# Where the reciprocal deviations of six layer norms are computed: GpSimd's power, or ScalarE's root with a Newton step on VectorE

## The chip, the cores and the metric

The kernel runs on one core of a Trainium2 chip. The core has five engines with a queue each: TensorE (PE in the profile; its weight loads are PEld), VectorE (DVE), ScalarE (ACT), GpSimd (POOL) and SyncE (SP), which here only issues transfers. The engines meet at semaphores. The metric is the device time of one execution in microseconds (us), smaller is better: the median of several runs.

## The reference

Two graph blocks over 50000 nodes of 128 features with 12500 edges, each followed by a layer norm of the sum of input and output. The first block is two graph convolutions with self loops and a sigmoid; the second is four levels of a gated recurrent cell (GRU) whose input is the sum over a node's edges.

```python
def _layernorm(x, axis=-1, eps=1e-05):
    m = jnp.mean(x, axis=axis, keepdims=True)
    v = jnp.var(x, axis=axis, keepdims=True)
    return (x - m) / jnp.sqrt(v + eps)
...
        h = gcn_conv(x, W1, b1, src, dst, n_nodes)
        h = gcn_conv(h, W2, b2, src, dst, n_nodes)
        return jax.nn.sigmoid(h)
...
        for l in range(NUM_LAYERS):
            m = x @ weight[l]
            agg = jax.ops.segment_sum(m[src], dst, num_segments=n_nodes)
            x = _gru_cell(agg, x, w_ih, w_hh, b_ih, b_hh)
        return x + node_embed
...
    x = _layernorm(x + _L0_gnn_ref(x, edge_index, L0_gnn_W1, L0_gnn_b1, L0_gnn_W2, L0_gnn_b2), axis=-1)
    x = _layernorm(x + _L1_gnn_ref(x, edge_index, L1_gnn_weight, L1_gnn_w_ih, L1_gnn_w_hh, L1_gnn_b_ih, L1_gnn_b_hh), axis=-1)
```

## The kernel before

Most nodes receive no edge. The kernel computes all nodes as if they had none (the dense part, about the first 1624 us), and the nodes with edges a second time (the sparse part, the tail), whose rows then overwrite the dense ones.

**The dense part** cuts the nodes into 49 tiles of 1024 (e = 0 to 48; 128 partitions by 8 blocks of 128). Each tile passes four GRU levels. Every engine runs one hand-written loop over steps d. In step d tile d passes levels 1 and 2 and tile d-1 passes levels 3 and 4 (`reset`, `new`, `update` on TensorE; the sigmoids and the tanh on ScalarE; `gates_in`, `moved`, `gated`, `new_state` on VectorE). Within the code these four passes are s = 0 to 3 of a step; `rS`, `zS`, `dS` and `hT` are their gate, update, difference and state tiles. In the same step tile d+1 gets its first norm, tile d+2 its first graph block (`turned`, `first_layer`, `sig`, `u`), and from d = 2 on tile d-2 its second norm's sums. The order on each engine is the order of the code; nothing is rescheduled.

**The norms.** `stats1` and `aggr` on VectorE leave mean and variance of tile d+1 in `agP`. One call of `norms(c)` on GpSimd then makes the scale `rsP` and the shift `nmP` of pair c = d+1: that is the first norm of tile c and, from c = 4 on, the second norm of tile c-4 beside it (16 columns in place of 8). It is four instructions, helper `rstd`, lines 626 to 631: add epsilon, negate the mean, raise to the power -1/2, multiply. ScalarE's `norm1(c, 0)` and `norm1(c, 1)` (line 1238, tile `xn`) apply it: they wait on the semaphore `nmr_ready_P`, and stand in step d right behind `turned(d+2)` and the gate `reset(d, 2)`. Behind `norm1(c, 0)` on ScalarE come `staged(d, 1)` and the sigmoid `zS` of pass 2; TensorE's next group, `new(d, 3)`, waits for that sigmoid.

**GpSimd's other work** stands in the same queue: 392 transfers with gathered or scattered rows (`transfers`, helper lines 620 and 663), 21 to a step. Five of them are issued ahead of `norms(d + 1)` in a step and 16 behind it:

```python
            for d in range(D + 2):
                k, n, m = hop2(d + 3, 0), hop2(d + 2, 0), hop2(d + 1, 0)
                at = START + d * EACH
                transfers(at, at + AHEAD)
                if m:
                    second_rows(m, 7, JC)
                if d + 1 < D:
                    norms(d + 1)
                transfers(at + AHEAD, at + EACH)
```

From step 7 to step 20 (but for step 13) the loops also carry the first hop of the edges (`messages`, `own_rows`, `segment`), which uses the gathered rows.

**ScalarE's tables.** Sigmoid and tanh come from one set of tables, the root from another. Where the code changes from one to the other, a table load (ACT_TABLE_LOAD) stands in ScalarE's queue. The kernel before uses the root once at the start (line 1307) and for the norms of the tail (`deviations`, line 1456, with VectorE's `last_scale`, lines 1942 to 1948).

Of the kernel before, what the change touches and what calls it, by code (L numbers as in the profile page):

```python
# [5 lines left out]
def gcn_resnorm_ggnn_resnorm(  # L6
# [18 lines left out]
    ALU = mybir.AluOpType  # L25
    ACT = mybir.ActivationFunctionType
# [5 lines left out]
    P = 128  # L32
    EPS = 1e-5
    JD = 8
    DW = P * JD
    D = -(-N // DW)
# [80 lines left out]
    def hop2(d, part):  # L117

        i, at = divmod(d - H2 - part, 2)
        return i if at == 0 and 0 <= i < NC else None  # L120

    ctx = ExitStack()
    with ctx:
        def sb(name, shape, dt=f32):
            return ctx.enter_context(nc.sbuf_tensor(name, shape, dt))

        def sem(name):
            return ctx.enter_context(nc.semaphore(name))
# [125 lines left out]
        agP, rsP, nmP = sb("agP", [P, 2 * JD, 2]), sb("rsP", [P, 2 * JD]), sb("nmP", [P, 2 * JD])  # L254
        agG, rsG, nmG = sb("agG", [P, JD, 2]), sb("rsG", [P, JD]), sb("nmG", [P, JD])
        ln1 = Norm("1", agP[:, 0:JD, :], rsP[:, 0:JD], nmP[:, 0:JD])
        ln2 = Norm("2", agP[:, JD:2 * JD, :], rsP[:, JD:2 * JD], nmP[:, JD:2 * JD])
        lnG = Norm("G", agG[:, :, :], rsG[:, :], nmG[:, :])
        eps_P, rstd_P, nmr_P = sem("eps_ready_P"), sem("rstd_ready_P"), sem("nmr_ready_P")
        eps_G, rstd_G, nmr_G = sem("eps_ready_G"), sem("rstd_ready_G"), sem("nmr_ready_G")  # L260

        BE = []
# [65 lines left out]
        xn_ready = sem("xn_ready")  # L328
# [8 lines left out]
        o_ready = sem("o_ready")  # L337
# [279 lines left out]
        def _(pool):  # L617
# [98 lines left out]
# [4 lines that stand above are left out]
                transfers(at, at + AHEAD)  # L720
                if m:
                    second_rows(m, 7, JC)
                if d + 1 < D:
                    norms(d + 1)
                transfers(at + AHEAD, at + EACH)
                if m == 0:
                    second_rows(m, 0, JC)
                if k:
                    second_rows(k, 0, 2)
                if n:  # L730
                    second_rows(n, 4, 6)
                if k:
                    second_rows(k, 2, 4)
                if n:
                    second_rows(n, 6, 7)
                i = hop2(d, 1)
                if i is not None:
                    norm_of_group(i)
# [15 lines left out]
            for l in range(LEVELS):  # L754
# [9 lines left out]
                for g in range(NG):  # L764
                    n = l * NG + g
# [412 lines left out]
        def _(act):  # L1178
# [46 lines left out]
            def own_rows(i, part):  # L1225
# [2 lines left out]
                    act.wait_ge(xddT_filled, max(i - 1, 0))  # L1228
                scaled_rows(xddA[i % 2], xdA[i % 2], lambda t: recrow[:, t, 1:2], i, xdd_ready, part)

            def norm1(e, part):
                if part == 0:
                    act.wait_ge(nmr_P, e + 1)
                    if e:
                        act.wait_ge(st_xn, 16 * e)
                        act.wait_ge(x1_filled, e)
                for j in range(part * 4, part * 4 + 4):
                    ins = nc.scalar.activation(xn[:, j, :], z1[:, j, :], ACT.Identity,  # L1238
                                               scale=ln1.rs[:, j:j + 1], bias=ln1.nm[:, j:j + 1])
                if part == 1:  # L1240
                    ins.then_inc(xn_ready, 1)
# [70 lines left out]
            for d in range(KEPT + 1):  # L1312
# [33 lines left out]
                    update(d, 1)  # L1346


                if d + 2 < D:
                    turned(d + 2)  # L1350
                if even:
# [144 lines left out]
        def _(dve):  # L1496
            V = nc.vector
            steps = [0]

            def chain(ins):  # L1500

                steps[0] += 1
                ins.then_inc(s_chain, 1)
                dve.wait_ge(s_chain, steps[0])
# [31 lines left out]
            def aggr(ln, n, count, normed, before):  # L1536
                dve.wait_ge(ln.stats, n + 1)
                if n:
                    dve.wait_ge(normed, before)
                for j in range(count):  # L1540
                    ins = V.bn_aggr(ln.ag[:, j, :], ln.st[:, j, :])  # L1541
                ins.then_inc(ln.aggr, 1)

            def u(e):
                dve.wait_ge(sb_filled, e + 1)
# [136 lines left out]
            def zD_rows(i):  # L1682
                dve.wait_ge(zD_filled, i + 1)
                if i:
                    dve.wait_ge(st_zD, 16 * i)
                for j in range(blocks_c(i)):
                    t = i * JC + j
                    ins = V.scalar_tensor_tensor(out=zD[:, j, :], in0=MG[:, j * P:(j + 1) * P], scalar=dinvD[:, t:t + 1],
                                                 in1=c_bc[:, :], op0=ALU.mult, op1=ALU.add)
                ins.then_inc(zD_left, 1)  # L1690
# [56 lines left out]
            for d in range(KEPT + 1):  # L1747
# [20 lines left out]
                    moved(d, 0)  # L1768
                if d + 1 < D:
                    aggr(ln1, d + 1, JD, nmr_P, d + 1)  # L1770
                if even:
                    gated(d, 0)

# [26 lines left out]
                    second_sum(j)  # L1800
                if k is not None:
                    zD_rows(k)
                if 2 <= d < KEPT + 2:
                    aggr(ln2, d - 2, JD, nmr_P, d + 2)
                if even:
# [146 lines left out]
            for q, (l, g) in enumerate(ORDER):  # L1952
                a, w, n, h = q % 2, width(q), DENSE + q, state(q)
# [3 lines left out]
                                       in1=rE[a][:, 0:w], op0=ALU.add, op1=ALU.mult).then_inc(t_ready, 1)  # L1957
# [50 lines left out]
```

## Time and profile before

| | |
|---|---|
| time, median of 3 runs | 2434.63 us (2434.26 to 2435.15) |
| the profiled execution | 2434.22 us, of which the span in the trace is 2432.3 us |
| TensorE busy | 91% of the span |
| VectorE busy | 82% |
| ScalarE busy | 68% |
| GpSimd busy | 56%, in the first quarter of the span 70 to 80% |
| TensorE's mean granted clock | 0.971 of full speed |

The profile is one execution recorded by the hardware. The shares of the whole span hide that the stages differ: GpSimd is nearly idle in the second half and full in the first quarter. What a step of the dense part is worth has to be read in that step, from what each engine waited for.

### The profile page before, as it was taken

The numbers are of one execution on the slowest core, as the hardware profiler recorded it, in microseconds if no ns is written. First come the engines' busy times: TensorE is split into PE (matmuls) and PEld (weight loads), VectorE is DVE, ScalarE is ACT, GpSimd is POOL, SyncE is SP. The second block draws the span as 40 slices with busy tenths as digits, with TensorE's granted clock in tenths as the row PEclk, the third lists the DMA queues.
The fourth block names the chain that finished last, engine by engine and source line by source line (L and its number), as shares of the span: only waits on it lengthen the run. The fifth ranks groups of instructions, "written<-read, shape, count | busy, mean of one in ns | idle before, by whom it ended". The sixth has DMA issues, their size and how long they took to land. (4 is left out here: it accounts for less than half of the span.)

```text
span 2432.3 us, 28668 instructions
## 1 busy us (share of the span) xinstructions
PE 2204.3 (91%) x8302; PEld 1194.5 (49%) x8302; DVE 2003.0 (82%) x3988; ACT 1665.4 (68%) x2549; POOL 1369.9 (56%) x1237
## 2 busy tenths in 40 slices
PE   5888999989999999999998989979999999988991
PEld 3444555545555555555554545544545545544440
DVE  4666789978899999999998888868787787789992
ACT  4566787877887888888887878755445445456662
POOL 4878888878861444444443332227627637457656
PEclk8999999999999999999999999989999999999995
DMA  4223445535454444444443333233323333353321
GB/s 140 80 88 128 158 146 181 169 129 165 155 162 135 157 144 153 152 156 155 156 155 139 134 139 135 106 121 96 87 81 106 87 88 111 93 163 107 93 73 43
DMA packets 220717, 307.94 MB, mean 127 GB/s; under 512 B 29476, under 2 KB 157210, under 8 KB 220306
## 3 DMA queue, kind: packets, MB, share of 16 engines
q1 hardware_dynamic: 187842, 255.66, 31.0%
q0 software_dynamic: 31360, 50.38, 8.3%
q8 instruction: 68, 1.11, 0.2%
q14 instruction: 87, 0.71, 0.1%
q10 hardware_dynamic: 1360, 0.07, 0.0%
HBM read 126.92 MB, written 180.36 MB: 126 GB/s over the span
## 5 line engine op out<-in xcount | busy, mean ns | idle before, releaser
L813 PE MATMUL pU<-hT,whT 128*128 128x512 f32 x1608 | 763.7, 609 | 70.4 <-ACT zS L1180 60.0
L813 PEld LDWEIGHTS pU<-hT,whT 128*128 128x128 f32 x1608 | 290.0, 193 | 378.0 <-issue 319.7
L1180 ACT ACTIVATE rS<-pU,brz 128x1024 f32<-128x1024 f32 (+2 forms) x309 | 289.1, 936 | 169.1 <-PE pU L1151 93.3
L1180 ACT ACTIVATE zS<-pU,brz 128x1024 f32<-128x1024 f32 (+2 forms) x309 | 286.4, 927 | 42.0 <-PE pU L813 27.4
L1559 DVE SCALAR_TENSOR_TENSOR rS<-pU,b,rS 128x1024 f32<-128x1024 f32 x183 | 233.3, 1275 | 61.9 <-ACT rS L1180 33.0
L626 POOL TENSOR_SCALAR rsP<-agP 128x16 f32<-128x16 f32 (+1 forms) x49 | 44.5, 907 | 412.5 <-DVE agP L1541 365.5
L813 PE MATMUL pU<-x1T,whT 128*128 128x512 f32 x588 | 272.5, 593 | 0.0
L1476 ACT ACTIVATE rS<-rS,b 128x512 f32<-128x512 f32 (+1 forms) x126 | 90.2, 715 | 238.9 <-DVE rS L1961 193.4
L1575 DVE TENSOR_TENSOR dS<-dS,zS 128x1024 f32<-128x1024 f32 x183 | 223.0, 1218 | 22.4 <-ACT zS L1180 7.6
L1568 DVE TENSOR_TENSOR dS<-hT,rS 128x1024 f32<-128x1024 f32 x134 | 163.4, 1219 | 94.6 <-ACT rS L1193 93.9
L1193 ACT ACTIVATE rS<-rS,b 128x1024 f32<-128x1024 f32 x183 | 209.3, 1144 | 40.8 <-DVE rS L1559 39.3
L1586 DVE TENSOR_TENSOR hT<-dS,rS 128x1024 f32<-128x1024 f32 x183 | 223.3, 1220 | 3.4
L795 PEld LDWEIGHTS pM<-ident,hT 128*128 128x128 f32 x1464 | 168.1, 142 | 115.1 <-issue 68.8
L1238 ACT ACTIVATE xn<-z,nmP,rsP 128x128 f32<-128x128 f32 x392 | 160.7, 483 | 82.8 <-POOL nmP L631 82.8
L795 PE MATMUL pM<-ident,hT 128*128 128x128 f32 x1464 | 194.3, 276 | 23.3 <-ACT xT L1209 13.0
L1254 ACT ACTIVATE stg<-pM 128x1024 f32<-128x1024 f32 x147 | 149.1, 1014 | 86.2 <-PE pM L795 85.5
L1956 DVE SCALAR_TENSOR_TENSOR rS<-pU,b,rS 128x512 f32<-128x512 f32 (+1 forms) x126 | 93.0, 738 | 92.0 <-PE pU L1158 85.1
L629 POOL TENSOR_TENSOR rsP<-rsP,mhalf 128x16 f32<-128x16 f32 (+1 forms) x49 | 143.8, 2936 | 0.0
L813 PEld LDWEIGHTS pU<-x1T,whT 128*128 128x128 f32 x588 | 102.4, 190 | 83.2 <-issue 83.2
L620 POOL DMA_INDIRECT hE<-in_x_dram,dstI x98 | 115.1, 1174 | 36.9 <-issue 28.8
L620 POOL DMA_INDIRECT hE<-in_x_dram,srcI x98 | 117.7, 1201 | 29.8 <-issue 29.8
L663 POOL DMA_INDIRECT rec<-recrow,scatI x98 | 110.2, 1124 | 33.0 <-issue 30.4
(238 smaller groups left out, 4452.7 us busy)
## 6 DMA issues: line engine op xcount, KB each, us to landing
tx<-stg SPq DMA_DIRECT2D x147, 512.0 KB, 2.8
xr<-in_x_dram SPq DMA_DIRECT2D x49, 512.0 KB, 3.7
tx<-xn SPq DMA_DIRECT2D x49, 512.0 KB, 3.0
xf<-tx SPq DMA_DIRECT2D x36, 512.0 KB, 4.6
out_dram<-vO SPq DMA_DIRECT2D x36, 512.0 KB, 5.5
tx<-stg SPq DMA_DIRECT2D x72, 256.0 KB, 2.2
xr<-tx SPq DMA_DIRECT2D x26, 256.0 KB, 2.8
xd_d<-hE SPq DMA_DIRECT2D x12, 512.0 KB, 5.6
```

What stands on the lines that cost most here:

```text
L620: nc.gpsimd.indirect_dma_start(out=buf[:, to + j, :], out_offset=None, in_=table, in_offset=bass.IndirectOffsetOnAxis(ap=ix[:, t + j:t + j ...
L629: nc.gpsimd.tensor_tensor(rs[:, c0:c1], rs[:, c0:c1], mhalf[:, c0:c1], ALU.pow).then_inc(rstd_ready, 1)
L795: ins = nc.tensor.transpose(to[:, j * P:(j + 1) * P], cols[:, j * P:(j + 1) * P], ident[:, :])
L813: ins = nc.tensor.matmul(to[:, b * 512:(b + 1) * 512], whT[:, c * P:(c + 1) * P], h[:, b * 512:(b + 1) * 512], start=True, stop=True)
L1180: return nc.scalar.activation(to, of, ACT.Sigmoid, bias=bias)
L1193: nc.scalar.activation(rS[a][:, :], rS[a][:, :], ACT.Tanh, bias=b3[:, 0, 2:3]).then_inc(tanh_ready, 1)
L1238: ins = nc.scalar.activation(xn[:, j, :], z1[:, j, :], ACT.Identity, scale=ln1.rs[:, j:j + 1], bias=ln1.nm[:, j:j + 1])
L1254: nc.scalar.activation(flat(stg[n % 2][:, :, :]), MU[:, :], ACT.Identity).then_inc(e_ready[k - 1], 1)
L1559: V.scalar_tensor_tensor(out=rS[n % 2][:, :], in0=U[1 - n % 2][:, :], scalar=b3[:, 1, 2:3], in1=rS[n % 2][:, :], op0=ALU.add, op1=ALU.mult ...
L1568: V.tensor_tensor(dS[:, :], (x1T if k == 0 else hT[e % 2])[:, :], rS[n % 2][:, :], ALU.subtract).then_inc(diff_ready, 1)
L1575: V.tensor_tensor(dS[:, :], dS[:, :], zS[n % 2][:, :], ALU.mult).then_inc(gated_ready, 1)
L1586: V.tensor_tensor(hT[e % 2][:, :], dS[:, :], rS[n % 2][:, :], ALU.add).then_inc(h_ready, 1)
```

## The change

Pairs c = 1 to 6 (steps d = 0 to 5) no longer call `norms(c)` on GpSimd. VectorE adds epsilon to the variances in `agP` itself (`variances_P`, right behind `aggr`), ScalarE takes the root (`deviations_P`, between `update(d, 1)` and `turned(d + 2)`), and VectorE turns the root into a reciprocal, refines it with one Newton step and makes `nmP` (`scales_P`, behind `new_state(d, 1)`, ahead of the second norm's `aggr` and of `gates_in(d, 2)`). Pair 0 and pairs 7 to 48 are as before.

```diff
+        BY_TABLE = range(1, 7)
+        sdP = sb("sdP", [P, 2 * JD])
+        sd_P = sem("sd_ready_P")
...
-                if d + 1 < D:
+                if d + 1 < D and d + 1 not in BY_TABLE:
                     norms(d + 1)
...
+            def deviations_P(c):
+                act.wait_ge(eps_P, c + 1)
+                act.wait_ge(nmr_P, c)
+                n = columns_P(c)
+                nc.scalar.activation(sdP[:, 0:n], agP[:, 0:n, 1], ACT.Sqrt).then_inc(sd_P, 1)
...
+                if d + 1 in BY_TABLE:
+                    deviations_P(d + 1)
                 if d + 2 < D:
                     turned(d + 2)
...
+                V.tensor_scalar(agP[:, 0:n, 1], agP[:, 0:n, 1], EPS, None, ALU.add).then_inc(eps_P, 1)
...
+                rs, of = rsP[:, 0:n], sdP[:, 0:n]
+                chain(V.reciprocal(rs, of))
+                chain(V.tensor_tensor(of, rs, rs, ALU.mult))
+                chain(V.tensor_tensor(of, of, agP[:, 0:n, 1], ALU.mult))
+                chain(V.tensor_scalar(of, of, -0.5, 1.5, ALU.mult, ALU.add))
+                V.tensor_tensor(rs, rs, of, ALU.mult).then_inc(rstd_P, 1)
+                dve.wait_ge(rstd_P, c + 1)
+                V.scalar_tensor_tensor(out=nmP[:, 0:n], in0=agP[:, 0:n, 0], scalar=-1.0, in1=rs,
+                                       op0=ALU.mult, op1=ALU.mult).then_inc(nmr_P, 1)
...
+                if d + 1 in BY_TABLE:
+                    variances_P(d + 1)
                 if even:
                     gated(d, 0)
...
+                if d + 1 in BY_TABLE:
+                    scales_P(d + 1)
```

ScalarE's queue in step 1, from the update gate of pass 1 to the first half of the norm. Names: `zS` and `rS` are gates, `xT` the turned input, `xn` the normed tile. Before:

```order
L1180 ACTIVATE zS<-pU,brz 128x1024 [waits z_filled]
L1205 ACTIVATE xT<-pM 128x1024 [waits sb_filled,xt_filled]
L1180 ACTIVATE rS<-pU,brz 128x1024 [waits h_ready,r_filled]
L1238 ACTIVATE xn<-z,nmP,rsP 128x128 [waits x1_filled,st_xn,nmr_ready_P]
L1238 ACTIVATE xn<-z,nmP,rsP 128x128 x3
```

And now:

```order
L1184 ACTIVATE zS<-pU,brz 128x1024 [waits z_filled]
L1242 ACT_TABLE_LOAD [waits nmr_ready_P]
L1242 ACTIVATE sdP<-agP 128x8 [waits eps_ready_P]
L1209 ACTIVATE xT<-pM 128x1024 [waits sb_filled,xt_filled]
L1184 ACT_TABLE_LOAD [waits h_ready]
L1184 ACTIVATE rS<-pU,brz 128x1024 [waits r_filled]
L1251 ACTIVATE xn<-z,nmP,rsP 128x128 [waits x1_filled,st_xn,nmr_ready_P]
L1251 ACTIVATE xn<-z,nmP,rsP 128x128 x3
```

Two table loads and the root have come in ahead of `rS`; the first load stands ahead of the wait for the variances.

VectorE's queue in step 1, from the new state of pass 0 to `gates_in` of pass 2. Before:

```order
L1586 TENSOR_TENSOR hT<-dS,rS 128x1024 [waits gated_ready]
L1568 TENSOR_TENSOR dS<-hT,rS 128x1024 [waits h_ready,tanh_ready]
L1575 TENSOR_TENSOR dS<-dS,zS 128x1024 [waits diff_ready,z_ready]
L1586 TENSOR_TENSOR hT<-dS,rS 128x1024 [waits t2_filled,gated_ready]
L1559 SCALAR_TENSOR_TENSOR rS<-pU,b,rS 128x1024 [waits n_filled,r_ready]
```

And now:

```order
L1626 TENSOR_TENSOR hT<-dS,rS 128x1024 [waits gated_ready]
L1608 TENSOR_TENSOR dS<-hT,rS 128x1024 [waits h_ready,tanh_ready]
L1615 TENSOR_TENSOR dS<-dS,zS 128x1024 [waits diff_ready,z_ready]
L1626 TENSOR_TENSOR hT<-dS,rS 128x1024 [waits t2_filled,gated_ready]
L1575 RECIPROCAL rsP<-sdP 128x8 [waits xn_ready,sd_ready_P]
L1576 TENSOR_TENSOR sdP<-rsP 128x8 [waits s_chain]
L1577 TENSOR_TENSOR sdP<-sdP,agP 128x8 [waits s_chain]
L1578 TENSOR_SCALAR sdP<-sdP 128x8 [waits s_chain]
L1579 TENSOR_TENSOR rsP<-rsP,sdP 128x8 [waits s_chain]
L1581 SCALAR_TENSOR_TENSOR nmP<-agP,rsP 128x8 [waits rstd_ready_P]
L1599 SCALAR_TENSOR_TENSOR rS<-pU,b,rS 128x1024 [waits n_filled,r_ready]
```

Six small instructions, each waiting for the one ahead of it, now stand between the new state and the next gate.

GpSimd's queue at the place of pair 1's norm, among the scatters (`rec`). Before:

```order
L663 DMA rec<-recrow,scatI 50000x2 [waits s_recsc0]
L626 TENSOR_SCALAR rsP<-agP 128x8 [waits xn_ready,aggr_ready_1]
L627 TENSOR_SCALAR nmP<-agP 128x8
L629 TENSOR_TENSOR rsP<-rsP,mhalf 128x8 [waits eps_ready_P]
L631 TENSOR_TENSOR nmP<-nmP,rsP 128x8 [waits rstd_ready_P]
L663 DMA rec<-recrow,scatI 50000x2 x6
```

And now:

```order
L667 DMA rec<-recrow,scatI 50000x2 [waits s_recsc0]
L667 DMA rec<-recrow,scatI 50000x2 x6
L667 DMA rec<-recrow,scatI 50000x2 [waits s_recsc1]
L667 DMA rec<-recrow,scatI 50000x2 x6
L667 DMA rec<-recrow,scatI 50000x2 [waits s_recsc0]
```

The norm's four instructions and their waits for VectorE and ScalarE are gone; the same holds at the places of pairs 2 to 6, and the next norm in the queue is that of pair 7.

## Rows read from the trace of the kernel before

**Rows 1.** The page, busy tenths of the span in 40 slices, GpSimd's line.

```profile
POOL 4878888878861444444443332227627637457656
```

**Rows 2.** Waits from 60 to 300 us: who <- for whom: total, times, longest us.

```profile
ACT xn L1238 <- POOL nmP L631: 28.0, 6, 6.7
...
PE pU L813 <- ACT zS L1180: 28.8, 6, 6.7
```

**Rows 3.** Timeline of GpSimd, step 1: start us, us, instruction [idle before <-releaser].

```profile
83.89 0.25 POOL L626 TENSOR_SCALAR rsP<-agP 128x8 f32<-128x8 f32 x1
...
86.18 0.20 POOL L631 TENSOR_TENSOR nmP<-nmP,rsP 128x8 f32<-128x8 f32 x1
```

**Rows 4.** Timeline of ScalarE, the norms' first halves in steps 1, 3 and 6.

```profile
86.42 1.65 ACT L1238 ACTIVATE xn<-z,nmP,rsP 128x128 f32<-128x128 f32 x4 [6.74 <-POOL nmP L631]
...
158.06 1.65 ACT L1238 ACTIVATE xn<-z,nmP,rsP 128x128 f32<-128x128 f32 x4 [5.43 <-POOL nmP L631]
...
265.53 1.65 ACT L1238 ACTIVATE xn<-z,nmP,rsP 128x128 f32<-128x128 f32 x4 [4.05 <-POOL nmP L631]
```

**Rows 5.** Stretches of pairs 1 to 6's norms on GpSimd: first stretch and sum.

```profile
core 0: us, POOL busy (x), PEclk, DMA share, GB/s
50.88:53.67 2.79, 2.36 (x5) 0.56 0.01 0
...
sum 27.31, POOL 25.04; mean POOL 4.17
```

**Rows 6.** Timeline of ScalarE around the roots at the start and in the tail.

```profile
28.29 0.28 ACT L1307 ACTIVATE isd<-degD 128x98 f32<-128x98 f32 x1
28.92 3.18 ACT L1238 ACTIVATE xn<-z,nmP,rsP 128x128 f32<-128x128 f32 x8 [0.35 <-POOL nmP L631]
...
1663.94 1.28 ACT L1456 ACT_TABLE_LOAD   x1
1665.23 0.22 ACT L1456 ACTIVATE sdE<-agE 128x16 f32<-128x16 f32 x1
1665.47 1.28 ACT L1180 ACT_TABLE_LOAD   x1
```

**Rows 7.** Timeline of VectorE in the tail: epsilon, first and last of the reciprocal chain.

```profile
1660.48 0.17 DVE L1933 TENSOR_SCALAR agE<-agE 128x16 f32<-128x16 f32 x1
...
1665.48 0.25 DVE L1942 RECIPROCAL rsE<-sdE 128x16 f32<-128x16 f32 x1 [0.15 <-ACT sdE L1456]
...
1666.61 0.17 DVE L1948 SCALAR_TENSOR_TENSOR nmE<-agE,rsE 128x16 f32<-128x16 f32 x1
```

**Rows 8.** Timeline of ScalarE, the gate ahead of the norm in step 0.

```profile
52.62 1.12 ACT L1180 ACTIVATE rS<-pU,brz 128x1024 f32<-128x1024 f32 x1 [7.14 <-PE pU L813]
```

**Rows 9.** Timeline of VectorE, the new states of pass 1 in steps 1 and 3.

```profile
79.17 1.23 DVE L1586 TENSOR_TENSOR hT<-dS,rS 128x1024 f32<-128x1024 f32 x1
...
153.48 1.22 DVE L1586 TENSOR_TENSOR hT<-dS,rS 128x1024 f32<-128x1024 f32 x1
```

**Rows 10.** Timeline of TensorE, `new(d, 3)` in steps 1, 5 and 7; a gate in step 38.

```profile
90.11 3.75 PE L813 MATMUL pU<-hT,whT 128*128 128x512 f32 x4 [6.69 <-ACT zS L1180]
...
232.96 2.48 PE L813 MATMUL pU<-hT,whT 128*128 128x512 f32 x4 [2.57 <-ACT zS L1180]
...
308.20 1.96 PE L813 MATMUL pU<-hT,whT 128*128 128x512 f32 x4 [0.94 <-ACT zS L1180]
...
1333.02 5.40 PE L813 MATMUL pU<-hT,whT 128*128 128x512 f32 x8 [1.92 <-ACT zS L1180]
```

**Rows 11.** Timeline of step 6: VectorE's sums of pair 7, GpSimd's start on it.

```profile
253.05 0.64 DVE L1541 BATCH_NORM_AGGREGATE agP<-st 128x2 f32<-128x6 f32 x8
...
259.25 0.68 POOL L626 TENSOR_SCALAR rsP<-agP 128x16 f32<-128x16 f32 x1
```

**Rows 12.** Waits of GpSimd from 300 to 745 us; ScalarE's norm in step 8.

```profile
POOL hE L620 <- ACT hE L1215: 6.3, 1, 6.3
...
341.62 1.65 ACT L1238 ACTIVATE xn<-z,nmP,rsP 128x128 f32<-128x128 f32 x4 [2.01 <-POOL nmP L631]
```

More of the change, by code:

```diff
@@ L1229, in own_rows, with columns_P @@
                 scaled_rows(xddA[i % 2], xdA[i % 2], lambda t: recrow[:, t, 1:2], i, xdd_ready, part)
+            def columns_P(c):
+                return 2 * JD if c >= 4 else JD
+            def deviations_P(c):
[3 more added lines that the diff above has]
+                nc.scalar.activation(sdP[:, 0:n], agP[:, 0:n, 1], ACT.Sqrt).then_inc(sd_P, 1)
             def norm1(e, part):
@@ L1542, in aggr, with variances_P, scales_P @@
                 ins.then_inc(ln.aggr, 1)
+            def variances_P(c):
+                dve.wait_ge(ln1.aggr, c + 1)
+                if c >= 4:
+                    dve.wait_ge(ln2.aggr, c - 3)
+                n = 2 * JD if c >= 4 else JD
+                V.tensor_scalar(agP[:, 0:n, 1], agP[:, 0:n, 1], EPS, None, ALU.add).then_inc(eps_P, 1)
+            def scales_P(c):
+                dve.wait_ge(sd_P, c)
+                dve.wait_ge(xn_ready, c)
+                if c >= 5:
+                    dve.wait_ge(o_ready, c - 4)
+                n = 2 * JD if c >= 4 else JD
+                rs, of = rsP[:, 0:n], sdP[:, 0:n]
[7 more added lines that the diff above has]
+                                       op0=ALU.mult, op1=ALU.mult).then_inc(nmr_P, 1)
             def u(e):
```

## The prediction

> **What bounds the kernel now.** I read the slices of the page first. GpSimd is 70 to 80% busy in nine of the first ten of 40 slices, some 600 us, and seldom again [rows 1]. It has 21 transfers and a norm in every step, so I ask who waits for it there. In the list of waits from 60 to 300 us (steps 1 to 6) ScalarE waits six times for GpSimd's `nmP`, 28.0 us in all, and TensorE six times, 28.8 us, for the sigmoid `zS` that stands behind that norm on ScalarE [rows 2]: one stall, seen on two engines. The timeline shows why GpSimd is late. Its four instructions for a pair take 2.5 us in step 1, but nothing idle is marked before the first of them: GpSimd came straight from a transfer [rows 3]. So the norm waits behind transfers, not for its sums. ScalarE's waits are 6.74 us in step 1, 5.43 in step 3, 4.05 in step 6 [rows 4]; in steps 1 to 5, which the change reaches, they sum to 28.0 - 4.05 = 23.9 us. The four of steps 2 to 5 make 23.9 - 6.74 = 17.2.
>
> From step 7 to step 18 GpSimd goes from transfer to norm to transfer without a pause but one (6.3 us, when its gathers wait for ScalarE), and ScalarE still waits some 2 us for it in a step [rows 12]. There GpSimd sets the pace of all engines. This splits the question: what the other engines gain in steps 0 to 5, and how far ahead GpSimd itself is when its transfers become the pace.
>
> **GpSimd.** The change takes six norms out of its queue. The stretches from the transfer before to the transfer behind, less a usual pause, sum to 27.3 us [rows 5]. Nothing else leaves or enters that queue; its 141 transfers between pairs 0 and 7 only come earlier.
>
> **ScalarE, per step.** Added: a table load, the root, and a load back ahead of the gate `rS`. From the tail, where the same three stand together: 1.28 + 0.22 + 1.28 = 2.78 us, with 0.01 to 0.02 between them [rows 6]. The root's set serves the copies too: at the start ScalarE went from the root to `xn` without a load [rows 6]; so `turned`, which is such a copy, costs no third load. The first load stands ahead of the wait for the variances, and in steps 1 to 5 the epsilon is done by then, since VectorE adds it ahead of `gated(d, 0)`. Behind the root wait `turned` (later by 1.5 us, with TensorE's `back` behind it) and `rS` (by 2.8, with TensorE's `update` and `new` behind it). TensorE has room: in step 1 it stood 6.69 us before `new(d, 3)` [rows 10].
>
> The Trainium skill ("ScalarE: Activation LUTs", section "What ACT_TABLE_LOAD costs") gives a switch 1283 ns for the load, as the rows have it, and 1380 ns for a drain besides, 2.66 us together. No row here shows such a drain as idle time.
>
> **VectorE, per step.** The epsilon is an instruction of 0.17 us that starts after `aggr` has ended and not under its end: 0.2 us, and I count it in full since VectorE has hardly a pause in that half of a step. The chain of six runs in the tail from 1665.48 to 1666.78: 1.30 us [rows 7], with 16 columns; 1.33 from the end of the instruction before. What waits behind it on VectorE, the second norm's `aggr` and `gates_in(d, 2)`, needs TensorE's `new(d, 2)`, which comes later still; that hides it there. But `norm1` now waits for it.
>
> **When the norm can start.** Count from the time at which ScalarE would have been free for it before. In step 1 that is 86.42 - 6.74 = 79.68. ScalarE now gets there 2.8 us later. VectorE's new state ends at 80.40 [rows 9], 0.7 after 79.68, and plus 0.2 and 1.33 its scales are there 2.25 us after it. The later one counts: 2.8. In step 3 ScalarE was free at 158.06 - 5.43 = 152.63 [rows 4] and the new state ends at 154.70 [rows 9]: 2.07 + 0.2 + 1.33 = 3.6 us, so VectorE ends last. The same 2.07 us stands in all four steps 2 to 5. Gain: step 1, 6.74 - 2.8 = 3.9; steps 2 to 5, 17.2 - 4 x 3.6 = 2.8. In step 0 ScalarE stood 7.14 us before its gate [rows 8], which hides both loads; the 0.2 of the epsilon stays. Together **6.5 us** by the end of step 5.
>
> **TensorE's clock.** After the stall the four matmuls of `new(d, 3)` take 3.75 us in step 1 and 2.48 in step 5, against 1.96 in step 7, where the gap before was 0.94 us [rows 10]: half the clock after long gaps, full after a short one. Over steps 1 to 5 these groups (3.75 the slowest, 2.48 the fastest of five) and the eight transposes behind each lose some 9.5 us, and the norm's chain runs through them. With the change the gap before `new(d, 3)` shrinks to about 1 us, but gaps of some 1.5 us (for `turned`) and 1.3 (for `rS`) open ahead of it. So the clock gives back between 0 and 9.5 us; no row has three such gaps in line, and I take the middle, 4.8.
>
> **From step 6 on.** Pair 7's sums ended at 253.05 + 0.64 = 253.69, and GpSimd started on them at 259.25, 5.6 us late [rows 11]. With 27.3 us less to do it now waits for the sums instead. So when it goes on to its transfers it is ahead of before by the other engines' gain plus 5.6. The others catch up: the waits of 4.05 us in step 6 and about 2 in step 8 are no longer needed. Then GpSimd's transfers set the pace as before, all shifted by one amount, and the tail follows it. The gain is 6.5 + 5.6 + (0 to 9.5) = **12.1 to 21.6 us**, in the middle 16.9; it stays under the 27.3 us that GpSimd saves, so GpSimd's slack is 5.7 us or more. From the profiled execution's 2434.22 us: 2417.3. The median lies 0.4 us higher: **2417.5 us**.
>
> **Rivals.**
> *Given back in GpSimd's stretch.* If the 141 transfers, which now run against a busier VectorE, are slower by more than the slack, GpSimd reaches pair 7 late and the others wait for it again. At 27 us lost (0.2 us a transfer) nothing is left: 2434. Between: 2423 to 2434. For it: GpSimd sets the pace later on. Against: the same transfers come in the same mix, and the slack.
> *A table switch costs more than its row.* With 1.38 us more for each of two loads ScalarE is free 5.5 us after the old point in place of 2.8; in step 1 that is 2.8 us lost, and in steps 2 to 5, where VectorE's 3.6 hid part, 1.9 each: 10.4 us. Gain 1.7 to 11.2: 2423 to 2433. This is what the rule of the Trainium skill named above would make of it; against it stand the rows of the tail, where the root follows the load at once and the gate its own.
> *Slower: the clock falls before `update` and `new`.* If the first of the new gaps already halves the clock, the eight matmuls behind it, which the norm's sigmoid waits for, go at half speed too. A gate's eight took 5.40 us after a gap of 1.92 [rows 10], 1.5 us more than twice the 1.96 of four; at half the clock throughout, 3.7 us more. Five times 3.7 is 18.5 us, against a gain of 12.1 without any help of the clock: 2441. It turns slower from 2.4 us a step on.
> *The change does not do what it says* is ruled out by the order of the queues: only pairs 0 and 7 to 48 are left on GpSimd.
>
> **How the numbers follow.** The forecast's mechanism 73% (2410 to 2424 with a little for the rest), a larger gain up to GpSimd's 27 us 2%, given back 11%, dearer switch 8%, slower by the clock 6%. About 0.2%, 4.9 us, is what a measurement of this kernel can tell from no change: faster means under 2429.8. To it go 73 + 2, half of the given-back (5) and 5 of the switch: 85%. Within 0.2%: 9%. Slower: 6%. The range takes in most of the given-back case and of the dearer switch: 2409 to 2429.
>
> **What would show it.** In the new profile ScalarE's waits for GpSimd's `nmP` are gone up to step 6, with short ones for VectorE's `nmP` (0.5 to 1 us) in steps 2 to 5; the loads are 12 of 1.28 us, with no idle time behind them; TensorE's gap before `new(d, 3)` is about 1 us; GpSimd waits for VectorE's sums at pair 7; in step 8 ScalarE waits some 2 us for GpSimd, as before. If the switch is dearer, the gap between load and root shows it; if the clock falls, `update` and `new` take over 4 us. I am wrong if GpSimd shows no wait at pair 7.

## The result, and the profile after

The changed kernel takes **2417.34 us** (median of 4 runs, 2416.05 to 2419.22), the kernel before beside it 2434.89 (4 runs, 2434.26 to 2435.79): a ratio of 0.9927, 95% interval 0.9912 to 0.9943, so 17.5 us less. The prediction said 2417.5. The profiled execution took 2417.45 us, with a span of 2415.6 against 2432.3 before and a mean granted TensorE clock of 0.975 of full against 0.971. In the code after, the lines around the change stand 4 to 44 lines further down.

GpSimd's line of the page, busy tenths in 40 slices, where [rows 1] have that of before:

```profile
POOL 3776788878851444444442333237527647457656
```

The second to fifth slice fell from 8 7 8 8 to 7 7 6 7; the six behind them, where GpSimd's transfers set the pace, read 8 8 8 7 8 8 in both. In the second half both lines read 2 to 7, so GpSimd is not nearly idle there, as was said of the time before; only the first quarter is full. The waits from 60 to 300 us (waiting instruction <- releaser: total, times, longest us) stand against [rows 2]:

```profile
POOL rsP L630 <- DVE agP L1556: 14.6, 1, 14.6
...
PE pM L799 <- ACT xT L1209: 7.4, 5, 1.5
...
PE pU L817 <- ACT rS L1184: 6.7, 5, 1.3
...
ACT xn L1251 <- DVE nmP L1581: 2.7, 4, 0.7
...
ACT xn L1251 <- POOL nmP L635: 1.1, 1, 1.1
```

ScalarE's six waits for GpSimd, 28.0 us, have become four short ones for VectorE's scales, 2.7 us, and one of 1.1 for GpSimd in step 7, which before had too (behind the end of that window). TensorE's 28.8 us behind that norm have become five gaps of 1.5 us ahead of `back` and five of 1.3 ahead of `update`. GpSimd, which had come 5.6 us late to pair 7, now waits 14.6 us there for VectorE's sums.

Step 3 shows the chain of the change. ScalarE's timeline (start us, length us, instruction, idle before in brackets), where [rows 4] have the norm of before:

```profile
148.03 1.28 ACT L1242 ACT_TABLE_LOAD   x1
149.32 0.22 ACT L1242 ACTIVATE sdP<-agP 128x16 f32<-128x16 f32 x1
149.45 1.01 ACT L1209 ACTIVATE xT<-pM 128x1024 f32<-128x1024 f32 x1
150.47 1.28 ACT L1184 ACT_TABLE_LOAD   x1
151.77 1.11 ACT L1184 ACTIVATE rS<-pU,brz 128x1024 f32<-128x1024 f32 x1
153.54 1.65 ACT L1251 ACTIVATE xn<-z,nmP,rsP 128x128 f32<-128x128 f32 x4 [0.66 <-DVE nmP L1581]
...
156.64 1.11 ACT L1184 ACTIVATE zS<-pU,brz 128x1024 f32<-128x1024 f32 x1 [0.55 <-PE pU L817]
```

The root follows its load by 0.01 us, the copy `xT` runs with the root's set, and the gate follows its load by 0.02. No idle time stands between them. VectorE's timeline beside it ([rows 7, 9] before):

```profile
151.00 1.23 DVE L1626 TENSOR_TENSOR hT<-dS,rS 128x1024 f32<-128x1024 f32 x1
152.14 0.25 DVE L1575 RECIPROCAL rsP<-sdP 128x16 f32<-128x16 f32 x1
...
153.33 0.17 DVE L1581 SCALAR_TENSOR_TENSOR nmP<-agP,rsP 128x16 f32<-128x16 f32 x1
```

The new state ends at 152.23 and the scales are there at 153.50, 1.27 us later; ScalarE was free at 152.88. So VectorE ends later than ScalarE, as it was to in steps 2 to 5. But `zS`, two instructions on, then waits 0.55 us for TensorE, and that ends last in this step. TensorE in steps 1 and 3, against [rows 10]:

```profile
84.75 1.09 PE L799 MATMUL pM<-ident,hT 128*128 128x128 f32 x8 [1.50 <-ACT xT L1209]
...
87.18 5.49 PE L817 MATMUL pU<-hT,whT 128*128 128x512 f32 x12 [1.33 <-ACT rS L1184]
...
152.93 7.10 PE L817 MATMUL pU<-hT,whT 128*128 128x512 f32 x12 [1.33 <-ACT rS L1184]
```

`update` and `new` are one group of twelve matmuls now, since the stall between them is gone. At full clock (granted 1.00 over it) it takes 5.49 us in step 1. After the same two gaps it takes 7.10 in step 3, at a granted 0.75: part of it ran at half the clock. In the second trace of the same kernel (`again`, below) it takes 8.39 in step 2:

```profile
118.95 8.39 PE L817 MATMUL pU<-hT,whT 128*128 128x512 f32 x12 [1.33 <-ACT rS L1184]
```

How the gain builds up can be read from ScalarE's first copy of layer 1's rows (`x1T<-pM`, line 1260): a step's time here is from the start of that copy to its start in the next step. Summed from the first gate `zS` of step 0:

| step | before, us | after, us | gained |
|---|---|---|---|
| 0 (from the first `zS`) | 17.56 | 17.79 | -0.2 |
| 1 | 35.08 | 29.08 | 6.0 |
| 2 | 34.76 | 33.54 | 1.2 |
| 3 | 36.90 | 33.84 | 3.1 |
| 4 | 37.10 | 33.85 | 3.3 |
| 5 | 33.36 | 33.01 | 0.4 |
| 6 | 38.74 | 31.31 | 7.4 |
| 7 | 36.02 | 36.03 | 0.0 |
| 0 to 7 | 269.52 | 248.45 | 21.1 |

From step 8 on the steps are alike (37.13 us in both). But the first `zS` itself came at 42.42 us before and at 46.70 after, 4.3 us later, ahead of any instruction that the change touches. 21.1 - 4.3 = 16.8 us is what the two profiled executions differ by.

### The profile page after: what moved, and what is told of

Same layout as the page of the kernel before. It is cut to its first block and busy times, and to the rows that moved or that the text cites. A ratio compares the mean times of both kernels' runs of the same rounds, so it can differ in the third digit from the quotient of the medians.

```text
span 2415.6 us, 28711 instructions
## 1 busy us (share of the span) xinstructions
PE 2197.9 (91%) x8302; PEld 1191.0 (49%) x8302; DVE 2011.6 (83%) x4030; ACT 1682.6 (70%) x2567; POOL 1338.8 (55%) x1213
## 3 DMA queue, kind: packets, MB, share of 16 engines
q8 instruction: 68, 1.11, 0.2%
## 5 line engine op out<-in xcount | busy, mean ns | idle before, releaser
L817 PE MATMUL pU<-hT,whT 128*128 128x512 f32 x1608 | 758.8, 606 | 49.8 <-ACT zS L1184 32.8
L1184 ACT ACTIVATE zS<-pU,brz 128x1024 f32<-128x1024 f32 (+2 forms) x309 | 286.5, 927 | 43.2 <-PE pU L817 28.6
L624 POOL DMA_INDIRECT hE<-in_x_dram,dstI x98 | 115.0, 1173 | 37.1 <-issue 28.8
L624 POOL DMA_INDIRECT recS<-rec,srcI x98 | 110.1, 1124 | 29.1 <-issue 29.1
```

What stands on the lines that cost most here:

```text
L624: nc.gpsimd.indirect_dma_start(out=buf[:, to + j, :], out_offset=None, in_=table, in_offset=bass.IndirectOffsetOnAxis(ap=ix[:, t + j:t + j ...
L817: ins = nc.tensor.matmul(to[:, b * 512:(b + 1) * 512], whT[:, c * P:(c + 1) * P], h[:, b * 512:(b + 1) * 512], start=True, stop=True)
L1184: return nc.scalar.activation(to, of, ACT.Sigmoid, bias=bias)
```

## The experiments

Each is the changed kernel with the edit shown, unless said otherwise. Times are medians; ratios are to the kernel before measured beside it, with the 95% interval. Line numbers in rows are those of that kernel.

### Two repeats: is the later start part of the change?

> The changed kernel once more, for the spread of its runs and of its start. In the first trace the time up to the first update gate of step 0 was 4.3 us longer than in the trace of before (46.70 against 42.42 us), ahead of any changed instruction. If that is chance, this trace starts elsewhere, between 42 and 47 us, and the runs spread over some 4 us around 2417. If the changed program always starts later, the gate stands at 46 to 47 us again.

> The kernel before, unchanged, for a second profile of its start. In the profile of before the first gate of step 0 starts at 42.4 us; in the nine profiles of the changed kernel and its variants at 46.0 to 47.3, ahead of any changed instruction. Theory that the start differs by chance from execution to execution: this profile shows 44 to 48 us. Rival, that the change itself delays the start (by its longer programs on VectorE and ScalarE, for instance): it shows 42 to 43 us again. Time in either case as before, 2433 to 2437.

The changed kernel again: 2417.0 us, ratio 0.9922 (0.9905 to 0.9939), first `zS` at 46.23 us. The kernel before again: 2434.0, ratio 0.9995 (0.9985 to 1.0004), first `zS` at 44.12. So the start of before moves by 1.7 us between two executions, and those of the changed kernel and its variants lie between 44.7 and 47.3: chance explains a part. Another part is the clock under `first_layer`, TensorE's four matmuls ahead of the gate; from before_again and from the changed kernel:

```profile
36.07 1.98 PE L807 MATMUL pM<-xT,W 128*128 128x512 f32 x4 [1.11 <-ACT x1T L1247]
```

```profile
37.04 3.59 PE L811 MATMUL pM<-xT,W 128*128 128x512 f32 x4 [1.11 <-ACT x1T L1260]
```

They run at a granted 1.00 in both profiles of before (1.98 us) and at about half (0.52 in the one shown) in all twelve of the changed kernel and its variants (3.4 to 3.8 us), after the same gap of 1.11 us. TensorE had stood 1.6 and 1.9 us ahead of the transposes before it in the two profiles of before, and 1.9 to 3.1 us in the twelve; whether that is the reason no run shows. What puts the clock down there stays open; it costs some 1.6 us of the gain. Where `first_layer` starts overlaps (34.37 and 36.07 us in before, 34.24 to 37.40 in the twelve), so there no more than chance is shown.

### GpSimd's slack: filling the emptied places

GpSimd gets four instructions of the same kind, on scratch columns that nobody reads, in the places of pairs 1 to 3 (filler3) or 1 to 6 (filler6); their semaphores are left out here:

```
+ nc.gpsimd.tensor_scalar(fillR[:, 0:n], mhalf[:, 0:n], 1.5, None, ALU.add)
+ nc.gpsimd.tensor_scalar(fillN[:, 0:n], mhalf[:, 0:n], -1.0, None, ALU.mult)
+ nc.gpsimd.tensor_tensor(fillR[:, 0:n], fillR[:, 0:n], mhalf[:, 0:n], ALU.pow)
+ nc.gpsimd.tensor_tensor(fillN[:, 0:n], fillN[:, 0:n], fillR[:, 0:n], ALU.mult)
```

> The changed kernel with GpSimd doing norms of the same shapes on constants, nobody waiting for them, at the places of pairs 1 to 3 (some 10.7 us by the old rows). Theory: GpSimd has 14.6 us to spare at pair 7, so nothing changes: 2416 to 2419 us, and its wait at pair 7 falls from 14.6 to about 4 us. Rival (GpSimd's freed time counts one for one, since its transfers set the pace): 2428 us.

> The same filling at the places of all six pairs (some 27 us). The norms of pairs 1 to 6 still come from VectorE. Theory: GpSimd reaches pair 7 some 27 - 14.6 = 12.7 us later than in the changed kernel, the others wait for it there, and most of the gain is given back: 2428 to 2432 us, with a wait of ScalarE for GpSimd in step 6 of 8 us or more. Rival (what counts is that nobody waits in steps 1 to 5): 2417 us.

filler3: 2416.88 us, ratio 0.9919 (0.9903 to 0.9936), the same as the changed kernel. GpSimd's timeline at pair 7:

```profile
246.36 1.15 POOL L631 TENSOR_SCALAR rsP<-agP 128x16 f32<-128x16 f32 x1 [3.52 <-DVE agP L1570]
```

Its wait fell from 14.6 to 3.5 us, and nothing else happened: that much of its saving is slack. filler6: 2427.92, ratio 0.9968 (0.9955 to 0.998), 10.6 us given back. GpSimd comes to pair 7 at 256.19 without a wait, and ScalarE's norm waits again:

```profile
260.05 1.65 ACT L1265 ACTIVATE xn<-z,nmP,rsP 128x128 f32<-128x128 f32 x4 [8.16 <-POOL nmP L636]
```

That is 26.7 us later than it comes there in the changed kernel (244.09 - 14.56 = 229.53), nearly the 27.3 of the norms. The filling itself is 18.8 of it; most of the rest is in the 141 transfers between pairs 0 and 7, which are busy for 158.9 us here, for 152.7 in the changed kernel and for 158.1 before. They got shorter with the norms gone, which the prediction did not have, and what makes them so no run shows. Of the 26.7 us the first 14.6 only use up the wait; 12.1 are left, and 10.6 came off the gain. Against the kernel before, GpSimd comes to pair 7 29.7 us earlier in the changed one (259.25 to 229.53), and of these 15.2 count.

### Half of the change

```
- BY_TABLE = range(1, 7)
+ BY_TABLE = range(1, 4)      # first3; range(4, 7) in last3
```

In last3 and in alternate below, the count that VectorE waits for follows the list.

> Only pairs 1 to 3 by the root; 4 to 6 back on GpSimd. Theory: the others gain some 10 us in steps 1 to 3, GpSimd is freed of 10.7 us and stood 7 us behind the sums at pair 4, so it does not wait there and its freed time is the bound: 10.7 us, 2424 us, with ScalarE waiting for GpSimd again from step 3 on. Rival (a share of the whole gain by pairs): 2426 us. Rival (waits of steps 1 and 2 avoided, less the added work): 7 us, 2428 us.

> Only pairs 4 to 6 by the root; 1 to 3 stay on GpSimd. Theory: the others gain what steps 3 to 5 gained in the changed kernel, some 6.8 us, and GpSimd, freed of 16.6 us, waits for the sums at pair 7 and is 6.8 + 5.6 = 12.4 us ahead there: 2422 to 2423 us. Rival (GpSimd's freed time counts): 2418 us. Rival (only the waits avoided): 2428 us.

first3 (pairs 4 to 6 back on GpSimd): 2421.71 us, ratio 0.9941 (0.9925 to 0.9958), some 2 us better than expected. GpSimd never waits for the sums. The first norm that is given back, pair 4's in step 3, still comes in time: GpSimd ends it at 148.13, ScalarE takes it at 149.86 without a wait, and the step lasts 29.27 us, where the changed kernel with its root has 33.84. From step 4 on ScalarE waits again:

```profile
149.86 1.64 ACT L1251 ACTIVATE xn<-z,nmP,rsP 128x128 f32<-128x128 f32 x4
...
184.66 1.65 ACT L1251 ACTIVATE xn<-z,nmP,rsP 128x128 f32<-128x128 f32 x4 [5.43 <-POOL nmP L635]
```

last3 (pairs 1 to 3 back): 2422.36, ratio 0.9952 (0.9936 to 0.9969), as expected; GpSimd waits 8.61 us at pair 7. The halves gain 14.0 and 11.6 us over the kernel before beside them (2435.74 and 2433.96), the whole 17.5, or 18.7 in the repeat: they overlap. With last3 GpSimd waits at pair 7 already, so what the first three pairs relieve it of only lengthens that wait; what they add must come through the other engines.

### What ScalarE's loads and VectorE's chain cost

No loads: a copy in place of the root, so that no table changes; the scales are then made of the variance itself.

```
- nc.scalar.activation(sdP[:, 0:n], agP[:, 0:n, 1], ACT.Sqrt)
+ nc.scalar.activation(sdP[:, 0:n], agP[:, 0:n, 1], ACT.Identity)
```

> Leaves out the root: ScalarE copies the variance instead, which needs no table load; all other instructions stay, the scales are wrong. Theory: the loads cost ScalarE 2.6 us a step but VectorE's chain ends later in steps 2 to 5, so only step 1 gains some 0.5 us, and TensorE's two new gaps of 1.5 and 1.3 us go, which gives back what its clock still loses (up to 2.3 us): 2414 to 2417 us. Rival (the loads are the price of the change): 5 x 2.6 = 13 us faster, 2404 us.

2420.8 us, ratio 0.9945 (0.9929 to 0.9962): 3.5 us **slower** than the changed kernel with twelve loads less, and a miss. The fastest of its four runs, 2419.6, is slower than all eight of the changed kernel (2414.0 to 2419.2). ScalarE's norm and TensorE's `new(d, 3)` in step 3:

```profile
154.58 1.65 ACT L1251 ACTIVATE xn<-z,nmP,rsP 128x128 f32<-128x128 f32 x4 [3.39 <-DVE nmP L1581]
```

```profile
158.28 3.75 PE L817 MATMUL pU<-hT,whT 128*128 128x512 f32 x4 [3.33 <-ACT zS L1184]
```

VectorE's chain ends last anyway, so the loads only moved ScalarE's idle time: 3.39 us in one piece ahead of the norm in place of 0.66. TensorE gets the same, one gap of 3.3 us in place of 1.5 and 1.3, and after it the four matmuls go at half the clock (3.75 us at a granted 0.50, as in [rows 10] after 6.69 us idle; 2.95 to 3.52 us in steps 2, 4 and 5). Steps 2 to 5 take 34.55, 35.62, 35.10 and 34.69 us against 33.54, 33.84, 33.85 and 33.01, or 35.12, 33.00, 35.20 and 32.99 in the repeat. Step 1, which keeps its clock, gets shorter by 0.6 (28.51).

Two switches more: a sigmoid's table and the root's are loaded once more ahead of each root, with a column each.

```
+ nc.scalar.activation(table[:, :], mhalf[:, 0:1], ACT.Sqrt, scale=-2.0)
+ nc.scalar.activation(table2[:, :], mhalf[:, 0:1], ACT.Sigmoid)
```

> Two more table loads a step: a root and a sigmoid on a constant column ahead of each root, some 3.0 us. Theory: ScalarE gets to the norm 5.8 us after the old point, so it ends last in every step: step 1 loses 3.0 us, steps 2 to 5 some 2.2 each, 11.8 us together and up to 5 more by TensorE's clock: 2429 to 2434 us. If each load also held a hidden drain of 1.4 us, 13 us more: over 2440 us. Rival (ScalarE has room): 2417 us.

2438.79 us, ratio 1.0019 (1.001 to 1.0029), and 21.4 us above the changed kernel (19.4 between the profiled executions): more than expected, and short of the 2440 of the hidden drain, so that the lines have to decide. ScalarE's timeline in step 3:

```profile
154.46 1.28 ACT L1241 ACT_TABLE_LOAD   x1
155.75 0.20 ACT L1241 ACTIVATE table<-mhalf 128x1 f32<-128x1 f32 x1
155.96 1.28 ACT L1242 ACT_TABLE_LOAD   x1
157.25 0.20 ACT L1242 ACTIVATE table<-mhalf 128x1 f32<-128x1 f32 x1
157.46 1.28 ACT L1245 ACT_TABLE_LOAD   x1
158.75 0.22 ACT L1245 ACTIVATE sdP<-agP 128x16 f32<-128x16 f32 x1
```

A load and its small activation take 1.50 us from start to start in steps 1 to 5, with 0.01 us between: 3.0 us a step, 15.0 together. Those steps are 18.4 us longer (32.96, 36.82, 37.18, 37.36, 37.45). The 3.4 above the loads are clock: the twelve matmuls of `update` and `new` take that much longer in the five steps together (36.2 us against 32.8). TensorE's gap ahead of `back` has grown to 4.5 us, and what follows it runs at half the clock:

```profile
159.94 1.97 PE L800 MATMUL pM<-ident,hT 128*128 128x128 f32 x8 [4.51 <-ACT xT L1210]
```

No Newton step: VectorE takes the reciprocal of the root alone.

```
- chain(V.reciprocal(rs, of))
- chain(V.tensor_tensor(of, rs, rs, ALU.mult))
- chain(V.tensor_tensor(of, of, agP[:, 0:n, 1], ALU.mult))
- chain(V.tensor_scalar(of, of, -0.5, 1.5, ALU.mult, ALU.add))
- V.tensor_tensor(rs, rs, of, ALU.mult).then_inc(rstd_P, 1)
+ V.reciprocal(rs, of).then_inc(rstd_P, 1)
```

> Leaves out the Newton step (four of VectorE's six small instructions); the scales are the plain reciprocal of the root. Theory: VectorE's chain shrinks by some 0.8 us, and since it ends last in steps 2 to 5 by about that much, 4 x 0.7 = 2.8 us come off: 2414 to 2415 us, and ScalarE's waits for nmP of 0.65 us in steps 2 to 5 are gone. Rival (hidden behind TensorE): 2417 us.

2417.4 us, ratio 0.9936 (0.992 to 0.9953): no difference from the changed kernel, where 2 to 3 us were expected; a miss. Two to three us are no more than the spread of the runs (2414.96 to 2419.85), so the steps have to tell. ScalarE's waits for VectorE's `nmP` are gone. Steps 1 to 5 take 29.08, 33.90, 33.84, 33.84 and 32.36 us: only step 5, at full clock in both, got 0.65 us. TensorE in step 3 shows why the others did not:

```profile
153.72 7.11 PE L817 MATMUL pU<-hT,whT 128*128 128x512 f32 x12 [1.33 <-ACT rS L1184]
```

The twelve matmuls behind the gap for the table load take 7.11 us, as in the changed kernel. They end last, and `zS` waits for them, so the norm may come 0.65 us earlier for nothing. Where the clock falls, the chain on VectorE is hidden.

### Further along: more pairs by the root, or a lighter split

alternate: the same replacement for pairs 8, 10, 12, 15 and 17 besides.

```
- BY_TABLE = range(1, 7)
+ BY_TABLE = (1, 2, 3, 4, 5, 6, 8, 10, 12, 15, 17)
```

> The changed kernel with pairs 8, 10, 12, 15 and 17 also taken by ScalarE's root and VectorE's chain. Theory that the replacement's price is set by the later of ScalarE (two loads and the root, 2.8 us behind its free point) and VectorE (new state plus 0.2 plus 1.33): in these steps VectorE's new state ends some 4.5 us behind ScalarE's free point, so the norm would start about 6 us behind it in place of 2 us with GpSimd: 4 us lost in each of five steps, of which GpSimd's relief of some 4 us gives back part in the next step: 2418 to 2428, slower than the changed kernel. Rival, that relief of GpSimd counts in full in its stretch because all else has slack: five times 4 us faster, 2397 to 2405.

2444.92 us, ratio 1.004 (1.0025 to 1.0054): 27.6 us above the changed kernel, and far outside what either theory gave. The step before pair 8's norm, ScalarE and then VectorE:

```profile
285.85 1.28 ACT L1184 ACT_TABLE_LOAD   x1
...
288.16 1.27 ACT L1219 ACTIVATE hE<-hE,recS 128x128 f32<-128x128 f32 x4
294.03 1.65 ACT L1251 ACTIVATE xn<-z,nmP,rsP 128x128 f32<-128x128 f32 x4 [4.61 <-DVE nmP L1581]
```

```profile
289.50 1.23 DVE L1626 TENSOR_TENSOR hT<-dS,rS 128x1024 f32<-128x1024 f32 x1
290.64 2.15 DVE L1728 SCALAR_TENSOR_TENSOR zD<-pG,recrow,c_bc 128x128 f32<-128x128 f32 x8
292.71 0.24 DVE L1575 RECIPROCAL rsP<-sdP 128x16 f32<-128x16 f32 x1
```

ScalarE is free at 289.42, 2.8 us later for its root and loads, and then waits 4.61 for the scales: 7.4 us in place of the 6 that I had worked out. In these steps VectorE has a product for the edges (`zD`, 2.1 us) between the new state and the chain; I had left it out. The five steps concerned take 44.0 to 44.9 us where the changed kernel has 36.0 to 40.4: 35 us lost. TensorE's clock has a share in that: its mean over the first of these steps is 0.92. Little comes back: 6.7 us in step 13. GpSimd, relieved, waits up to 17.7 us for VectorE's sums and up to 11.6 for ScalarE's edge rows, and the steps between still take 37.04 us.

split: the changed kernel, and in pairs 7 to 19 VectorE adds the epsilon and negates the mean, so that GpSimd has two of the four instructions left.

```
+ SPLIT = range(7, 20)
  ...
+ V.tensor_scalar(nmP[:, 0:n], agP[:, 0:n, 0], -1.0, None, ALU.mult)
+ V.tensor_scalar(agP[:, 0:n, 1], agP[:, 0:n, 1], EPS, None, ALU.add).then_inc(eps_P, 1)
  ...
+ nc.gpsimd.tensor_tensor(rsP[:, 0:n], agP[:, 0:n, 1], mhalf[:, 0:n], ALU.pow).then_inc(rstd_P, 1)
+ nc.gpsimd.tensor_tensor(nmP[:, 0:n], nmP[:, 0:n], rsP[:, 0:n], ALU.mult).then_inc(nmr_P, 1)
```

> For pairs 7 to 19 VectorE adds the epsilon and negates the means, right behind its sums, and GpSimd keeps the power and the multiply: two of its four instructions leave it, 1.5 to 3.7 us a step by their rows, some 1.85 as a rule. Theory that GpSimd's transfers set the pace of all engines from step 7 to 18: each of some ten steps gets shorter by what leaves GpSimd until ScalarE or VectorE ends last, ScalarE's wait of about 2 us a step goes, and the total falls by 10 to 20 us more, to 2398 to 2407. Rival, that the stretch is set by another engine or by transfers whose pace is DMA's: the total stays within 3 us of the changed kernel's, 2414 to 2420, and GpSimd gets idle time in steps 7 to 18 instead.

**2404.25 us**, ratio 0.9868 (0.9852 to 0.9885): 13.1 us under the changed kernel and 31 under the one before, the best of all. The waits from 300 to 745 us, of the changed kernel and then of split:

```profile
ACT xn L1251 <- POOL nmP L635: 27.2, 11, 4.3
```

```profile
POOL rsP L650 <- DVE agP L1577: 22.1, 9, 4.7
...
ACT xn L1259 <- POOL nmP L652: 2.8, 1, 2.8
```

ScalarE's waits for GpSimd are gone but one, and GpSimd waits for VectorE's sums. So GpSimd did set the pace there. But a steady step falls only from 37.13 to 36.65 us, by 0.5 of the 2.0 that ScalarE had waited. Busy time in that step of split (us from and to, length, then each engine's busy time and count, granted clock, DMA share, GB/s):

```profile
core 0: us, PE busy (x) PEld busy (x) DVE busy (x) ACT busy (x) POOL busy (x), PEclk, DMA share, GB/s
369.14:405.79 36.65, 35.46 (x158) 20.55 (x157) 33.72 (x64) 30.34 (x52) 27.86 (x24) 1.00 0.54 168
```

TensorE is busy for 35.46 us of the 36.65, which leaves room for little more. Half of the gain is one place, step 13, which takes 32.39 us in place of 38.81; the changed kernel's waits for GpSimd were longest around it (3.2, 4.3 and 3.7 us).

split_all, the edit against split: no root on ScalarE for these norms; pairs 1 to 6 are split too.

```
- BY_TABLE = range(1, 7)
+ BY_TABLE = ()
- SPLIT = range(7, 20)
+ SPLIT = range(1, 20)
```

> The lighter edit in place of this one: pairs 1 to 6 too are split (VectorE adds the epsilon and negates the means, GpSimd keeps power and multiply), and ScalarE has no root and no table loads there. GpSimd then keeps 17.0 us of power and 1.3 of multiply of its 27.3 for these pairs, 8 to 9 us leave it. Theory that what counts in steps 1 to 6 is GpSimd's lateness: as with six filled places, where 18.8 us of filling cost 10.6, it is late again from step 2 or 3 on, ScalarE waits for it, and the total is 8 to 14 us over that of the kernel with split pairs 7 to 19 and roots for 1 to 6: 2412 to 2418. Rival, that the first 8 us of relief bring nearly all: 2402 to 2408, and the root on ScalarE with its loads is not worth its place.

2410.57 us, ratio 0.9899 (0.9883 to 0.9916), 6.3 us above split: between the two theories, 1.4 under the first. ScalarE's waits from 60 to 300 us:

```profile
ACT xn L1259 <- POOL nmP L652: 16.8, 6, 4.0
```

With two instructions less in each place ScalarE still waits six times, 16.8 us of the 28.0 [rows 2]. So in pairs 1 to 6 the root is worth about 6 us over the lighter edit (7.5 by the ratios), for two table loads a step.

## Why the prediction was right, point by point

**GpSimd late because of its transfers, and 5.6 us late at pair 7.** It held. Emptied of six norms, GpSimd started on pair 7 at 244.09 us after waiting for the sums:

```profile
244.09 1.15 POOL L630 TENSOR_SCALAR rsP<-agP 128x16 f32<-128x16 f32 x1 [14.56 <-DVE agP L1556]
```

Before it was 259.25 [rows 11]: 15.2 us earlier, or 19.4 counted from the first `zS`. Only the six places changed in its queue, and filling them takes most of the gain back (filler6).

**ScalarE's 2.78 us a step.** Right to 0.1 (2.72 in step 3): twelve loads of 1.28 and six roots of 0.2, in steps 1 to 5 with 0.01 to 0.02 between. The Trainium skill ("ScalarE: Activation LUTs", section "What ACT_TABLE_LOAD costs") adds a drain of 1380 ns to a switch. The rows of this case do not show it: not in the ten loads of steps 1 to 5, and not in two_switches, where three in line come 1.50 us apart with their activations. By that page the ten extra switches of steps 1 to 5 there, with their activations of 0.2, would be an estimated 28.6 us (10 x (2.66 + 0.2)); they cost 15.0 by the rows and 18.4 by the steps' times. The rival of the dearer switch falls.

**VectorE's chain of 1.33 us and 0.2 of epsilon.** Right: 1.27 us from the new state's end in step 3, and step 0, where only the epsilon should show, got longer by 0.23. The later of ScalarE and VectorE counted as said: no wait in step 1, and 0.65 to 0.68 us for `nmP` in steps 2 to 5, predicted 0.8 (3.6 less 2.8). What was not seen is that where the clock falls, TensorE's twelve matmuls end later still, so that these waits cost nothing there (no_newton). The prediction added the two, 3.6 us for the scales and the clock's loss on top; they lie side by side, and only the later counts. **This is the term that was mis-sized:** the shorter waits were put at 6.7 us (3.9 and 2.8). Steps 1 to 5 gained 13.9 us, 5.1 of it by the clock (next point), which leaves 8.8 for the waits. Where ScalarE's 2.8 counts in place of 3.6, as in steps 2 to 4, it is 0.8 us more a step, an estimated 2.4 in all, which is about the difference of 2.1.

**The clock: 0 to 9.5 us, taken at 4.8.** The middle was a choice without a row behind it, and it came out: 5.1. Before, `new(d, 3)` took 3.75 and 2.48 us in steps 1 and 5 [rows 10] and in steps 2 to 4:

```profile
125.49 3.42 PE L813 MATMUL pU<-hT,whT 128*128 128x512 f32 x4 [3.87 <-ACT zS L1180]
...
161.76 3.75 PE L813 MATMUL pU<-hT,whT 128*128 128x512 f32 x4 [5.37 <-ACT zS L1180]
...
198.44 3.75 PE L813 MATMUL pU<-hT,whT 128*128 128x512 f32 x4 [5.16 <-ACT zS L1180]
```

With the transposes behind them these groups lost some 9.6 us against full clock. After, the group of twelve takes 5.49, 6.81, 7.10 and 7.11 us in steps 1 to 4, in step 5 the groups are at full clock, and so are the transposes: 4.6 us lost against the 5.49 of step 1. `new(d, 3)` no longer stands behind a long gap, but runs on from `update` or, in step 5, follows a gap of 0.6 us; the two new gaps do cost clock, in some steps. The rival by which these gaps make it slower had the mechanism right and its price too high: 1.3 to 1.6 us in such a step, 2.9 and 3.0 in the repeat, not 3.7, and not in every step. Which steps lose it differs between executions of the same kernel: in the repeat steps 2 and 4 took 35.12 and 35.20 us, where the first profile has 33.54 and 33.85.

**Pair 7's own norm, left out of the sum.** With the sums as its start GpSimd's four instructions took 4.7 us (244.09 to 248.79), before 6.2 (259.25 to 265.49): 1.5 us more gained. Little of that need come from the change: in the repeat of before they took 5.0.

**The start, not foreseen.** 4.3 us lost between the two profiled executions, 1.6 of it by the half clock of `first_layer` and 2.7 ahead of it, of which 1.7 is what two executions of before differ by.

The sum, with the waits as what is left of steps 1 to 5 and the rest as measured, from the first `zS`: 8.8 - 0.2 + 5.1 + 5.6 + 1.5 = 20.8, and 21.1 in the table; less 4.3 it is 16.8. The predicted 16.9 came from 6.5 + 5.6 + 4.8. **The mechanism was right; that the number is right to 0.2 us is partly luck**, since 2.1 more from the waits, 0.3 from the clock and 1.5 from pair 7 made up for most of the start's 4.3. (Its last addition is off by as much: 2417.3 + 0.4 is 2417.7, not 2417.5.)

**From step 8 on.** As said: the waits of ScalarE for GpSimd in step 8 are 2.01 us in both, and the steps 37.13.

```profile
324.83 1.65 ACT L1251 ACTIVATE xn<-z,nmP,rsP 128x128 f32<-128x128 f32 x4 [2.01 <-POOL nmP L635]
```

"Given back in GpSimd's stretch" did not happen: beside the busier VectorE the 141 transfers took 5.4 us less and not more, and the slack of 5.7 us or more was there, and 14.6. That GpSimd sets the pace later was right too, but split shows that it does so by 0.5 us a step only, where a wait of 2.0 seemed to promise more.

## What to carry to other kernels

Where a queue of transfers makes a small norm late, what counts is when that engine next has to wait for its own input: relieve it until it waits there, and no further (here about half of the relief was wait). Ask at each place where the replacement would run which instruction now stands ahead of it on the new engine: the same edit gained 17.5 us in pairs 1 to 6 and lost 27.6 in five later ones, because there ScalarE's wait to be saved was 1.1 to 3.7 us in place of 2.6 to 6.7, and a 2.1 us product stood ahead of the scales on VectorE. Before removing an idle-looking cost, look at what gap it leaves on TensorE.

## What the runs showed of the hardware that was not expected

- Idle time on TensorE cost more clock in one piece than in two. Gaps of 1.5 and 1.3 us left the twelve matmuls behind them at full clock in some steps (5.49 us) and slowed them in others (6.81 to 8.46 in the two profiles of the changed kernel); one gap of 3.3 us halved the clock for the four behind it (3.75 us in step 3) and for the transposes after them. Taking twelve table loads away thus made the kernel 3.5 us slower.
- At the same gaps the granted clock differs from execution to execution: the same step of the same kernel takes 33.5 or 35.1 us. In steps of the one kind a shorter chain on VectorE shows, in the other it does not.
- GpSimd's small instructions have no fixed time, as far as its spans tell: the power on 128x16 took 3.97 us at pair 7 before, 2.94 in the repeat of before and after the change, and the negation of the mean 0.27 us there and 3.34 in the next step. In that step (changed kernel, GpSimd and then VectorE) it ends at 283.65, just after VectorE's scan, which ends at 283.59:

```profile
280.31 3.34 POOL L631 TENSOR_SCALAR nmP<-agP 128x16 f32<-128x16 f32 x1
```

```profile
280.18 1.22 DVE L1626 TENSOR_TENSOR hT<-dS,rS 128x1024 f32<-128x1024 f32 x1
281.31 2.28 DVE L1701 TENSOR_TENSOR_SCAN agg<-contB,mT 128x1024 f32<-128x1024 bf16 x1
```

The Trainium skill ("SBUF — State Buffer", section "SBUF: two separate sides") says that VectorE, with two inputs from that memory, and GpSimd share a pair of ports, which the one that starts first holds for its whole instruction. The rows agree with it if the pair stays with VectorE from `hT`, which starts 0.13 us ahead of the negation, into the scan behind it; no run here tested it by itself. If it holds, a norm that stays on GpSimd has a price that depends on what VectorE does beside it.
